# Narrow matmuls moved into the early units of TensorE, and six put into the last feed-forward

## What was changed

The 14 `z` behind the units from the second `F` on are gone from the order; three after the first `F` stay, and every `z` is now one matmul on the full array. A narrow matmul, once per unit, goes into the unit's own PSUM bank before the unit's waits for its input: in the four units of the first two context key groups, in the six of the context values of the first layer, and in the first six `u` of the last feed-forward. The unit's first matmul then overwrites it. The units now claim the bank ahead of waiting for their input. The bank table is written anew. The order of all other work is the same.

```diff
     PE="""
-FzzzzFzFzFzVzVzVzxVzxVzfzfzfzfzkkFzkkFmmmmVkkkk
+FzzzFFFVVVxVxVffffkkFkkFmmmmVkkkk
...
+def narrow(e):
+
+    if e[:2] in (("fc", 0), ("vc", 0)):
+        return int(e[0] == "vc" or e[2] < 2)
+    if e[:2] == ("u", 5):
+        return int(e[2] < 6)
+    return 0
...
+            def pause(e, to):
+                if narrow(e):
+                    pe.wait_ge(s.act_const, PICKS)
+                for _ in range(narrow(e)):
+                    pe.matmul(to[0:HD, 0:2 * 7 * HD], selector[0:HD, 0:HD], selector[0:HD, :], start=True, stop=True)
...
-            scored = False
...
                 elif kind == "fc":
                     _, layer, g, i = e
+                    to = claim(e)
+                    pause(e, to)
                     pe.wait_ge(s.ctx_lo, at(("cxl", layer, 3 * i + 2)))
                     pe.wait_ge(*ctx_chunk_ready(("fc", layer, g)))
-                    to = claim(e)
...
                 elif kind == "vc":
                     _, layer, i = e
+                    to = claim(e)
+                    pause(e, to)
                     pe.wait_ge(s.ctx_lo, at(("cxl", layer, i)))
-                    to = claim(e)
...
                 elif kind == "u":
                     _, p, f = e
+                    to = claim(e)
+                    pause(e, to)
                     pe.wait_ge(*chunk_ready(e))
-                    to = claim(e)
...
                 elif kind == "z":
 
                     pe.wait_ge(s.act_const, PICKS)
-                    to = claim(e)
-                    if scored:
-                        pe.matmul(to[:, 0:2 * 7 * HD], selector[:, 0:P], selector[:], start=True, stop=True)
-                    else:
-                        for _ in range(2):
-                            pe.matmul(to[0:HD, 0:2 * 7 * HD], selector[0:HD, 0:HD], selector[0:HD, :], start=True, stop=True)
+                    pe.matmul(claim(e)[:, 0:2 * 7 * HD], selector[:, 0:P], selector[:], start=True, stop=True)
```

More of the change, by code:

```diff
@@ L113 @@
     PE="""
[L114 to L118, removed]
+FzzzFFFVVVxVxVffffkkFkkFmmmmVkkkkfmmtfsfftFFssskmmkkktvsvtmmmmsskskkkatmmmtmssattsssssszaayyyyzzzzzzzzzzzxzxzzzfffkkmmmmmmmzzkkmmmmmmmmftmmmmsmmstmmmm
+sssssmsmsasmsmmmkmsamtmtmmmksamssmskmmsssassmmssmsmmmmtmkmammmmtmmamsmsmsmmmssmsssmatssstsssaasssssssasXssXXaaXXXyyyyFFxxFuuuzzDuuDuDDDuuuDDuDuDDuuDuF
+DuuDDDDVVxxFfffkkkkfmfkmkkmmvkttmmfmsmsvsskkkttffmkmsssmmakkstkkFmtmsmmssgtsatssassVayyyyVVxxVffkfmmkkmmkmmmmFmmmmmmmFtmmfmtmsmmsmsssmmsmmssmammssmsks
+mmamtkmmmmmmatmsmmssmssmmsmmsaksssssmamtmkmmmsstamsmssmmmssmmamtmsmsmsssatssasssssssasssaayyyygzzzzzzzzxxzzzzuuuuDDuuDDuuDDuuuDDDuuDuDDuuDDDD
 """,
@@ L138 @@
 BANK_TABLE = """
[L139 to L142, removed]
+012345671230471234015012601736017460137610705254235425354237564123471520364712034162734161257340612734506127345620731420731341523047152304721304721437
+023170423176403176407315460634175603415034653046537406532740653427065342706452307654307645307645307430512746305126356312312312371243724563247630147621
+307632014670312607341207432617432706145027146027140261472617326041732504732610743261507436150743150263451604253164032175602317625301762530176253107623
+51706217510627510604512706541267504167504167501647501647016325471632547125647312563120563
 """
@@ L752, in _ @@
                     kp, keys = (CP, kstc) if cross else (TP, kst)
-                    scored = True
                     if c == 0 and j % 2 == 0:
```

## The computation

```python
xn = _adaln(x, noise_emb, ln1_w, ln1_b)
q, k, v = jnp.split(xn @ qkv_w.T, 3, axis=-1)
q, k = _rope(q), _rope(k)
x = x + _attn(q, k, v) @ sa_out_w.T
xn = _adaln(x, noise_emb, ln2_w, ln2_b)
q = _rope(xn @ q_w.T)
k = _rope(context @ k_w.T)
v = context @ v_w.T
x = x + _attn(q, k, v) @ ca_out_w.T
xn = _adaln(x, noise_emb, ln3_w, ln3_b)
x = x + (jax.nn.gelu(xn @ ffn_w1.T + ffn_b1, approximate=False) @ ffn_w2.T + ffn_b2)
```

## The kernel as it stood

| | before |
|---|---|
| time, median of 2 | 432.64 us (430.89 to 434.38) |
| profiled execution | 434.59 us, span of its slowest core 432.8 us |
| spans of cores 0 to 7 | 431.7, 424.9, 424.7, 424.6, 432.8, 424.9, 425.7, 426.8 us |
| mean granted TensorE clock of core 4 | 0.988 |
| TensorE busy | 403.0 us (93%) |
| VectorE busy | 326.3 us (75%) |
| ScalarE busy | 268.8 us (62%) |
| GpSimd busy | 134.6 us (31%) |
| chain that ended last | TensorE 76%, VectorE 10%, DMA 6%, issue 3% |

### Its profile

How to read it: one execution, slowest core, us unless ns; L and a number is a source line. 1 busy time by engine, 2 the same in 40 slices (tenths; PEclk the granted TensorE clock), 3 DMA queues, 4 the chain that set the end, 5 groups by cost and what they waited for, 6 DMA issues and landing times.

```text
span 432.8 us, 9064 instructions; the slowest of 8 cores (424.6 to 432.8 us)
## 1 busy us (share of the span) xinstructions
PE 403.0 (93%) x3194; PEld 324.9 (75%) x3194; DVE 326.3 (75%) x776; ACT 268.8 (62%) x551; POOL 134.6 (31%) x135
## 2 busy tenths in 40 slices
PE   0999999989789999999989999999999999979995
PEld 0776789766577767798869788887888777768893
DVE  3476689997999999877478777897879877446463
ACT  6324477675356787647665569877287676357660
POOL 3201545013310149041324265005345100227470
PEclk9999999999988999999999999999999999999999
DMA  7937835493875750035896765831382600226631
GB/s 203 322 105 190 258 90 140 146 275 94 194 264 157 164 141 3 2 97 165 249 286 227 217 207 152 251 120 26 121 228 97 156 2 2 86 59 202 179 109 42
DMA packets 33211, 65.23 MB, mean 151 GB/s; under 512 B 4272, under 2 KB 5040, under 8 KB 33168
## 3 DMA queue, kind: packets, MB, share of 16 engines
q1 hardware_dynamic: 33168, 64.67, 50.8%
HBM read 56.51 MB, written 3.53 MB: 139 GB/s over the span
## 4 chain that ended last, share of the span: by engine, by line
PE 76%; DVE 10%; DMA 6%; issue 3%; ACT 2%; POOL 2%; SPq 1%; DVEq 0%; ACTq 0%
PE ps L67 15%; PE ps L68 14%; PE ps L69 14%; PE ps L732 6%; PE ps L759 6%; PE ps L777 6%; PE ps L780 5%; DMA sb_raw<-main 4%; PE ps L802 2%; PE ps L667 2%; PE ps L747 2%; DMA sb_kstc<-sb_srck 1%; DVE sb_res L1067 1%; DMA sb_ctx_raw<-ctxt 1%; DVE sb_rec L1035 1%
## 5 line engine op out<-in xcount | busy, mean ns | idle before, releaser
L1235 POOL TENSOR_TENSOR sb_w_lo_parts<-sb_raw,sb_w_hi_parts 128x512 fp32r<-128x512 f32 x76 | 100.2, 1339 | 216.4 <-ACT sb_w_hi_parts L1088 216.4
L1088 ACT ACTIVATE sb_w_hi_parts<-sb_raw 128x512 fp32r<-128x512 f32 x112 | 66.0, 627 | 20.0 <-DMA sb_raw<-main 16.3
L1179 ACT ACTIVATE sb_pt<-ps 125x448 f32<-125x448 f32 (+1 forms) x128 | 61.4, 548 | 13.4 <-PE ps L759 11.6
L67 PE MATMUL ps<-sb_xh,sb_w_hi_parts 128*128 128x224 f32 x224 | 62.8, 280 | 3.9 <-POOL sb_xl L1258 2.6
L1003 DVE TENSOR_REDUCE sb_shift<-ps 112x1 f32<-112x376 f32 x128 | 61.5, 540 | 4.9 <-PE ps L732 4.6
L68 PE MATMUL ps<-sb_xl,sb_w_hi_parts 128*128 128x224 f32 x224 | 61.8, 276 | 0.0
L69 PE MATMUL ps<-sb_xh,sb_w_lo_parts 128*128 128x224 f32 x224 | 61.8, 276 | 0.0
L67 PEld LDWEIGHTS ps<-sb_xh,sb_w_hi_parts 128*128 128x128 f32 x224 | 43.4, 194 | 7.9 <-issue 5.6
L68 PEld LDWEIGHTS ps<-sb_xl,sb_w_hi_parts 128*128 128x128 f32 x224 | 43.4, 194 | 0.7
L759 PE MATMUL ps<-sb_qst,sb_kstc 99*125 99x224 f32 (+1 forms) x256 | 42.2, 283 | 1.8 <-ACT sb_qst L1171 1.4
L69 PEld LDWEIGHTS ps<-sb_xh,sb_w_lo_parts 128*128 128x128 f32 x224 | 43.4, 194 | 0.0
(11 more groups left out here) (134 smaller groups left out, 886.7 us busy)
## 6 DMA issues: line engine op xcount, KB each, us to landing
sb_raw<-main SPq DMA_DIRECT2D x160, 256.0 KB, 4.5
sb_kstc<-sb_srck SPq DMA_DIRECT2D x48, 93.8 KB, 3.4
sb_kstc<-kflat SPq DMA_DIRECT2D x12, 375.0 KB, 7.1
sb_raw<-ctxw SPq DMA_DIRECT2D x16, 256.0 KB, 6.6
kflat<-sb_srck SPq DMA_DIRECT2D x4, 750.0 KB, 4.6
sb_ctx_raw<-ctx SPq DMA_DIRECT2D x2, 768.0 KB, 8.3
sb_ctx_raw<-ctxt SPq DMA_DIRECT2D x6, 250.0 KB, 6.5
sb_row_bias<-rows SPq DMA_DIRECT2D x4, 256.0 KB, 5.1
```

The costliest lines, as they stand in the source:

```text
L67: pe.matmul(out, a_hi, b_hi, start=first, stop=False)
L1088: act.activation(split_chunk(c)[0], raw(i), ACT.Copy).then_inc(s.w_hi, 1)
L1179: act.activation(probs(p, g, c)[:, j, :, :], bank(("s", p, g, c, j))[0:kp, 0:2 * N].rearrange("p (a n) -> p a n", a=2), ACT.Exp, scale=SCA ...
L1235: pool.tensor_tensor(lo, raw(i), f32(hi), ALU.subtract).then_inc(s.w_lo_pool, 1)
```

## A guess before measuring

The prediction took TensorE to bound the kernel at the start and VectorE to set the pace from 62 us. Its sum was 432.6 - 3.6 - 2 + 1.3, about 428.3 us, range 422.5 to 433.5.

## Timing with the edit

Run time went down by 0.97%.

The changed kernel takes 427.39 us (median of 14, 425.82 to 431.64) against 432.47 us (13 runs) for the kernel before; the ratio is 0.9903, with a 95% interval of 0.9871 to 0.9935. That is 4 to 5 us less, clear of the noise and short of 2%. In the profiled execution (427.06 us) the cores' spans are 417.6 to 425.3 us, where before they were 424.6 to 432.8 us.

The account below looks back on a forecast made before the run.

Parts of the forecast that it names:

- The cost of a narrow matmul: In the early units and last feed-forward, each added narrow matmul costs 0.26 us; nine early ones cost 2.3 us.
- A wait that wasn't there: After the first unit, some 1.5 us of the first eight narrow matmuls covered a real wait for the last context tile.
- How much of it reaches the end: Of 5.2 us saved on early TensorE, 70%, 3.6 us, reaches the end, as VectorE sets the pace from 62 us.
- The six in the last feed-forward: In the last feed-forward, five of six narrow matmuls cost 0.26 us each, 1.3 us; the first hides in a wait.
- The late rise of the clock: In the opening, less filler may make the late clock rise, seen on core 4, come sooner; counted at 2 us.
- The danger named: Waiting TensorE stays at slow clock some 16 us longer on one core, losing 8 us: about 437 us; slower by over 2%: 0.06.

Follow-up runs that it names:

- the early part of the change alone: The changed kernel without the six narrow matmuls of the last feed-forward; ratio to the kernel before 0.9843 (0.9788 to 0.9898), 427.66 us beside 435.13 us.
- the second record of the kernel before: The kernel before, unchanged, run once more to record all eight cores; clock rises at 14.1 to 28.9 us, first residual sum at 103.9 us in the mean.

## Review

### Why the prediction was right

The time (427.4 us against 428.3 us forecast, ratio 0.9903, 0.9871 to 0.9935) came out as forecast, by a sum whose terms were off in both directions and offset each other, so that it came within 1 us is in part luck.

**The main cause.** The kernel is faster because TensorE, on the path from 12 us on, spends less of its opening on narrow filler. A pair of narrow matmuls behind a unit cost 0.71 us, a single one within a unit 0.51 us, by the starts of the matmuls around them. Of the 17 fillers of the old opening 13 stood behind later units and all went, 13 x 0.71 = 9.2 us; of the ten new narrow ones one runs in TensorE's opening idle time and one belongs to the group after the first unit, so eight cost 4.1 us. In that group the fourth filler went too: eight narrow matmuls before, three full with one narrow after. From the last matmul of the first unit to the first of the second it was 2.2 us before and 1.6 us after (means of 18 and 16 core records whose clock rose before 20 us). That makes 9.2 - 4.1 + 0.6 = 5.7 us. Counted directly, by the start of the same matmul in both orders, TensorE in these records is 4.9 us ahead at 62 us; of the 0.8 us between, 0.2 us is idle time of TensorE between 28 and 62 us, of which the kernel before has none; the rest isn't placed. In the same records the end of phase 0 moved from 102.7 us (kernels with the old opening) to 97.9 us (with the new one), 4.8 us. With the early part of the change alone the kernel had a ratio of 0.9843 to the kernel before, 6.8 us.

**The cost of a narrow matmul** was the step that failed. The prediction took 0.26 us each, half of what the chain of waits shows for a pair. The chain splits the time of the change of form between the filler and the matmul behind it (0.32 us under a single narrow one, and 0.20 us more than usual under the next), and what it leaves under the filler's line is too little. A full matmul of the same columns, tried in the same places, costs 0.21 us; a narrow one costs 0.51 us, 0.30 of it for the change from the full array and back. The error struck twice, with opposite signs: the pairs taken out were worth more than was said, and the singles put in cost more.

**A wait that wasn't there.** The prediction took 1.5 us off, as time in which the eight narrow matmuls after the first unit covered a wait for the last tile of the context. After the change TensorE has no idle time between 13 and 28 us on any of the eight cores, and with the ten narrow ones left out as well it has none on seven of eight, so no such wait was there to cover. Too much off here and too low a price of the filler gave 5.2 us on TensorE, close to the 4.9 us counted, by luck.

**How much of it reaches the end** was put too low, at 70%, on the ground that VectorE, 26.82 of 28 us busy from 62 us on, sets the pace. Nearly all arrives: 4.8 of 4.9 us at the end of phase 0, and 4.7 us at the end of phase 1. By the end of phase 4 it is 5.4 us (369.4 to 364.0 us); the 0.7 us more arose in the first feed-forward, where two of the 18 old records lost some 6 us. So VectorE's full stretch moved forward nearly whole. A larger lead isn't kept so well: with one full matmul in place of each pair TensorE was 6.9 us ahead at 62 us, and the end of phase 0 came 5.8 us sooner.

**The six in the last feed-forward** were put at 1.3 us and cost 2.5 us: that stretch went from 52.97 to 55.5 us on every core, five times 0.51 us, the first hidden in a wait as foreseen. Put into the kernel before by themselves they gave a ratio of 1.0064 (1.0022 to 1.0106). Without them the clock fell at the start of that stretch on 4 of 40 cores, which cost those cores 1.6 us, and with them on none of 24, too few to show that they prevent it. Even if they do, paying 2.5 us on all cores for 1.6 us on one in ten is a loss.

**The late rise of the clock** was counted at 2 us, and that was about right. With the old opening 6 of 24 core records show the rise at 23.9 to 29.5 us, and their phase 0 ends at 108.5 us in the mean, 5.8 us after the others; with the new one none of 16 rises after 17.8 us. That is 1.5 us for the mean core, and more for the slowest, which is picked from eight. In those six the eight narrow matmuls after the first unit ran to their end at the low clock; in the other 18 the clock had risen by then. What in the opening holds the rise back was not settled. It is not the new narrow matmuls that cure it, since without them all eight rose by 17.6 us. The kernel before with one full matmul in place of each pair rose by 17.4 us on all eight, and with one narrow in place of each pair at 20.2 to 21.2 us on three of eight. These two differ in the form alone, and the one with single narrow matmuls differs from the kernel before in the number alone, but with eight core records of each, three late ones against none can be chance; the place wasn't varied.

**The danger named**, that a TensorE that waits would stay at the low clock and the kernel take 437 us, did not come: in the records of the change no core rose after 17.8 us.

In mean core terms: 4.8 us by less filler and 1.5 us by no late rise, less 2.5 us in the last feed-forward, gives 3.8 us; the slowest core got 4 to 5 us. The rest isn't placed. Single cores also lose some 5 us in a feed-forward that takes about 57 us and now and then 61 to 62 us; 3 of 64 core records show that, all with the old order of TensorE.

### What to carry to other kernels

Price filler on TensorE by the starts of the real matmuls around it, not by its own row: a small one that switches the array's form cost 0.51 us where a full one with the same columns cost 0.21 us. If filler is wanted to keep the clock up, use the form of the work around it: with that alone the kernel before came to 0.9798 (0.9753 to 0.9842), more than the whole change brought. And try it without: with three full fillers after the first unit and none behind the later ones the clock rose by 17.6 us on all eight cores, at a ratio of 0.977 from two executions. Look at all eight cores for the moment at which the clock rises, since the slowest of them sets the time.

### What the runs showed of the hardware

- A matmul on 32 rows and 32 columns between matmuls on 128 x 128 costs 0.51 us, a full one of the same 448 columns 0.21 us, both at the high clock; a second narrow one right behind the first adds 0.20 us.
- A TensorE that is busy without a gap can run at the low clock for 17 us from its first real matmul (core 4 of the second record of the kernel before: 12.05 to 28.9 us), and the granted clock in the windows says 1.00 all that time. The distance between the starts of like matmuls, 0.31 us against 0.17 us, shows it.
- The moment of the rise differs by up to 15 us between the eight cores of one execution of one program (14.1 to 28.9 us in that record).
- After a stretch in which TensorE was busy 2.13 of 4 us, the clock fell to 0.61 in the next 4 us slice and cost 1.6 us (core 5 of the changed kernel without the six late narrow matmuls). In the 40 core records without the six, with the same low stretch in each, it fell in 4 and stayed at 1.00 in 36.
